# Vision tower on one core: other tiles for side stages, four max products in a clump inside the expert stage, the key clear on GpSimd

**Trace summary.** How to read it: one execution, slowest core, us unless ns; L and a number is a source line. 1 busy time by engine, 2 the same in 40 slices (tenths; PEclk the granted TensorE clock), 3 DMA queues, 4 the chain that set the end, 5 groups by cost and what they waited for, 6 DMA issues and landing times.

```text
span 4009.4 us, 62395 instructions
## 1 busy us (share of the span) xinstructions
PE 3808.9 (95%) x21508; PEld 1330.0 (33%) x21508; DVE 2919.7 (73%) x5003; ACT 2586.6 (65%) x4720; POOL 858.0 (21%) x1263
## 2 busy tenths in 40 slices
PE   6989999999999999999999999999999999999896
PEld 3223333333333333333333333333333333333232
DVE  4867868678686877868677786877868677787672
ACT  0556766667666666766667666666666667666564
POOL 4122213122121312213122121312212132221211
PEclk7899999999999999999999999999999999999998
DMA  5203111222122122111222122122101212111100
GB/s 107 39 18 64 38 35 33 46 49 44 26 41 47 33 44 47 38 29 33 48 47 44 31 41 43 33 46 49 41 23 33 57 38 44 35 34 25 29 4 6
DMA packets 119067, 156.36 MB, mean 39 GB/s; under 512 B 24847, under 2 KB 66575, under 8 KB 118717
## 3 DMA queue, kind: packets, MB, share of 16 engines
q1 hardware_dynamic: 118753, 152.38, 19.0%
HBM read 120.01 MB, written 29.36 MB: 37 GB/s over the span
## 4 chain that ended last, share of the span: by engine, by line
PE 83%; ACT 6%; issue 4%; DVE 4%; SPq 2%; POOL 1%; DMA 1%; ACTq 0%; POOLq 0%; DVEq 0%
PE acc L911 24%; PE side_st L897 22%; PE nat L885 19%; PE side_st L854 3%; PE side_st L750 3%; PE side_st L727 2%; PE side_st L840 2%; ACT hidden L1067 2%; ACT prob L1095 2%; PE side_st L807 1%; DVE tile_max L1307 1%; PE side_st L772 1%; SPq L525 1%; PE side_st L780 1%; PE side_st L765 1%
## 5 line engine op out<-in xcount | busy, mean ns | idle before, releaser
L1307 DVE TENSOR_REDUCE tile_max<-nat 128x1 f32<-128x512 f32 x4096 | 2586.2, 682 | 942.8 <-PE nat L885 908.5
L1095 ACT ACTIVATE prob<-side_st 128x512 f32<-128x512 f32 x4096 | 2205.0, 600 | 1276.6 <-PE side_st L897 1244.3
L897 PE MATMUL side_st<-q_rows,k_rows 99*128 99x512 bf16 x4096 | 1563.2, 384 | 24.1 <-ACT prob L1095 11.3
L885 PE MATMUL nat<-k_rows,q_rows 96*128 96x512 bf16 x4096 | 1532.3, 385 | 31.7 <-DVE tile_max L1307 25.3
L911 PE MATMUL acc<-prob,v_padded 128*32 128x512 f32 x8192 | 1095.9, 607 | 14.5 <-ACT prob L1095 13.6
L897 PEld LDWEIGHTS side_st<-q_rows,k_rows 99*128 99x128 bf16 x4096 | 398.7, 98 | 1190.6 <-ACT prob L1095 790.4
L885 PEld LDWEIGHTS nat<-k_rows,q_rows 96*128 96x128 bf16 x4096 | 400.8, 98 | 510.0 <-DVE tile_max L1307 278.1
L1468 POOL TENSOR_SCALAR max_parts<-neg_max 128x16 bf16<-128x16 f32 x128 | 26.3, 205 | 1853.4 <-DVE neg_max L1314 1853.3
L911 PEld LDWEIGHTS acc<-prob,v_padded 128*32 128x32 f32 x8192 | 162.3, 108 | 377.3 <-ACT prob L1095 214.9
L840 PE MATMUL side_st<-ln_rows,w 64*128 64x512 f32 x512 | 139.5, 622 | 28.7 <-ACT hidden L1067 23.2
L1393 POOL TENSOR_SCALAR ln_s<-ln_s 128x8 f32<-128x8 f32 x64 | 12.9, 202 | 673.0 <-DVE ln_s L1199 669.4
(11 more groups left out here) (126 smaller groups left out, 2001.5 us busy)
## 6 DMA issues: line engine op xcount, KB each, us to landing
q_rows<-q_scratch SPq DMA_DIRECT2D x576, 64.0 KB
k_rows<-k_scratch SPq DMA_DIRECT2D x192, 192.0 KB
x_rows<-in_x SPq DMA_DIRECT2D x62, 512.0 KB, 6.4
q_scratch<-hidden SPq DMA_DIRECT2D x32, 384.0 KB
k_scratch<-hidden SPq DMA_DIRECT2D x96, 128.0 KB
group_weights<-in_routed SPq DMA_DIRECT2D x64, 129.0 KB, 2.1
q_rows<-max_rows SPq DMA_DIRECT2D x512, 3.0 KB
out_h<-out_rows SPq DMA_DIRECT2D x16, 256.0 KB, 2.1
```

What stands on the lines that cost most here:

```text
L885: eng.matmul(NAT[use % len(NAT)][:, :], QA[u][0:K_NAT, h, c:c + P], KA[u][0:K_NAT, h, kh * 512:kh * 512 + 512], start=True, stop=True)\
L897: eng.matmul(RING[TILE_BANK[n0 + n]][:, :], KA[u][0:K_ALL, h, t * P:t * P + P], QA[u][0:K_ALL, h, half * 512:half * 512 + 512], start=True ...
L1095: eng.activation(prob[:, n % TILES, :], RING[TILE_BANK[n0 + n]][:, :], ACT.Exp).then_inc(exp_done, 1)
L1307: eng.tensor_reduce(mx[:, q % 2, j // 8, j % 8 // 2, j % 2:j % 2 + 1], NAT[use % len(NAT)][:, :], AX.X, ALU.max).then_inc(nat_free, 1)
```

**Starting point.**

| what | value |
|---|---|
| median of three runs | 4012.2 us |
| the profiled execution's own time | 4011.17 us |
| its span | 4009.4 us |
| mean granted clock of TensorE | 0.982 |
| PE busy | 3808.9 us (95%) |
| DVE busy | 2919.7 us (73%) |
| ACT busy | 2586.6 us (65%) |
| POOL busy | 858.0 us (21%) |
| PE in the chain of waits | 83% |
| PE before L840 (`FW`), waiting for ACT `hidden` | 23.2 us in 16 waits |
| key clear on DVE, L1182 | 2 of 3472 ns |
| 1600 to 1850 us: PE / DVE / ACT busy | 243.74 / 188.24 / 170.12 us |
| 220 to 230 us: PE busy, granted clock | 6.05 us, 0.66 |
| 3710 to 3720 us: PE busy, granted clock | 6.88 us, 0.83 |
| 3800 to 3810 us: PE busy, granted clock | 6.12 us, 0.66 |

**Reference program.**

```python
h = _L0_tok_ref(x, W)                      # (16, 1024, 64)
h = h + _L0_attn_ref(_layernorm(h), ...)   # 8 heads of width 8, bias of a 7-periodic table
h = h + _L0_ffn_ref(_layernorm(h), ...)    # one routed expert of 16 per 256 tokens, 2 layers
h = h + _L1_attn_ref(_layernorm(h), ...)   # 8 heads of width 8
h = h + _L1_ffn_ref(_layernorm(h), ...)
# attention, per head
attn = softmax(q @ k.T * scale + bias)
out = attn @ v
# last net
mask = one_hot(top_k(x @ Wg + bg, 2)).sum(-2)            # 2 of 8 experts for each token
h = gelu(einsum('td,edh->teh', x, W1) + b1)
y = einsum('teh,ehd->ted', h, W2) + b2
out = einsum('ted,te->td', y, mask)
```

**Change tried.** Five things are done. (1) Around `FW`, `max_tiles` gives other tiles to the max products: four of them are issued after the second expert of `FW`, and in the twelve tiles that follow the lead falls back, one tile in three having no such product; VectorE and GpSimd follow the same list. (2) The side stages of the middle part move by minus one to plus seven tiles, the embedding's by one. (3) In the two short lists stages move by one to three tiles, and the 24 loads of `RL` are put at single tiles in two groups of twelve, where all were at one. (4) The next to last pair's short list starts at tile 132 (135 before), the middle list at 135 (133 before). (5) The two clears of `KA` are on GpSimd, where they were on VectorE. In the pairs 0 and 14 the SyncE stages are also given their tile number.

```diff
+AHEAD = 4
...
-                                (20, "LN2", "a"), (21, "BO"), (29, "TR", "a"), (33, "H1"), (38, "L0"),
-                                (44, "L1"), (49, "WO"), (56, "LN1", "1"), (62, "LN2", "1"),
-                                (71, "TR", "1"), (77, "QK", 1), (80, "QV", 1)):
+                                (20, "LN2", "a"), (21, "BO"), (29, "TR", "a"), (32, "H1"), (37, "L0"),
+                                (43, "L1"), (49, "WO"), (56, "LN1", "1"), (62, "LN2", "1"),
+                                (71, "TR", "1"), (76, "QK", 1), (85, "QV", 1)):
...
-                                (42, "TR", "1"), (44, "QK", 1), (46, "QV", 1), (54, "SCR", 1),
-                                (54, "VC", 1), (58, "RL", 1)):
-            put(n + dn, name, b, *more, every=0 if name in ("SCR", "RL") else 2)
+                                (43, "TR", "1"), (46, "QK", 1), (49, "QV", 1), (55, "SCR", 1),
+                                (55, "VC", 1)):
+            put(n + dn, name, b, *more, every=0 if name == "SCR" else 2)
+        for k, part in enumerate(side_parts([("RL", b, 1)])):
+            at[n + (58 + k if k < 4 * PARTS else 73 + k)].append(part)
...
-        put(97, "TOKB", r + 2)
-        put(102, "TOKC", r + 2)
-        put(105, "LN1", r + 2, "0")
+        put(98, "TOKB", r + 2)
+        put(103, "TOKC", r + 2)
+        put(106, "LN1", r + 2, "0")
...
-            short_middle_of(r + 1, 135)
+            short_middle_of(r + 1, 132)
         else:
-            middle_of(r + 1, 133)
+            middle_of(r + 1, 135)
...
+def max_tiles(side, n):
+    def extra(m):
+        for slot in range(m, max(m - 3 * AHEAD, -1), -1):
+            if any(x[0] == "FW" for x in side.get(slot, ())):
+                return AHEAD - (m - slot) // 3
+        return 0
+    return range(n + SUPER + LEAD + (extra(n - 1) if n else 0), n + SUPER + LEAD + extra(n) + 1)
...
                             side_stage(stage, found[n, k],
-                                       n0 + n if kind == "first" or kind == "pair" and 0 < it < B - 2 else 0)
+                                       n0 + n if kind in ("first", "pair") else 0)
...
                         mm.then_inc(fw_ready, 1)
+                        for where in between if e == 1 else ():
+                            nat(*where)
...
+                    tiles = max_tiles(side, n)
+                    between = [(kind, it, n0, m) for m in tiles[:-1]]
...
-                            side_stage(stage, found[n, k], n0 + n, n)
-                    ahead = n + SUPER + LEAD
-                    q = ahead // SUPER
+                            side_stage(stage, found[n, k], n0 + n, n, between)
...
-                    if kind != "last" or q < SUPERS:
-                        nat(kind, it, n0, ahead)
+                    for m in tiles[len(between):]:
+                        if kind != "last" or m < ATTN:
+                            nat(kind, it, n0, m)
...
-                if name == "ZK":
-                    eng.wait_ge(st_ready, ATTN if b == 1 else ATTN * (2 * B - 2))
-                    eng.memset(KA[b][64:K_MAX, :, :], 0.0).then_inc(keys_clear, 1)
...
+                if name == "ZK":
+                    alone(eng.wait_ge(st_ready, ATTN if b == 1 else ATTN * (2 * B - 2)))
+                    alone(eng.wait_ge(wc_ready, n["WCA"]))
+                    eng.memset(KA[b][64:K_MAX, :, :], 0.0).then_inc(keys_clear, 1)
+                    alone(eng.wait_ge(keys_clear, 1 if b == 1 else 2))
```

More of the change, by code:

```diff
@@ L736, in tok_block, with side_stage @@
                 return mm
-            def side_stage(stage, n, tile, slot):
+            def side_stage(stage, n, tile, slot, between=()):
                 name, b, k, is_last, *more = stage
@@ L1179, in side_stage @@
                 name, b, k, is_last, *more = stage
-                if name == "ZK":
-                    eng.wait_ge(st_ready, ATTN if b == 1 else ATTN * (2 * B - 2))
-                    eng.memset(KA[b][64:K_MAX, :, :], 0.0).then_inc(keys_clear, 1)
-                elif name == "TOKC":
+                if name == "TOKC":
                     eng.wait_ge(ho0, at(b))
@@ L1334, in body @@
                         ins.then_inc(s_late, 1)
[L1335 to L1340, removed]
+                    for m in max_tiles(side, n):
+                        if kind != "last" or m < ATTN:
+                            reduce_tile(n0, m)
+                            if m % SUPER == SUPER - 1:
+                                super_max(n0, m // SUPER)
                     for k, stage in enumerate(side[n]):
@@ L1386, in side_stage @@
                     return
-                if name == "LN1":
+                if name == "ZK":
[3 more added lines that the diff above has]
+                    alone(eng.wait_ge(keys_clear, 1 if b == 1 else 2))
+                elif name == "LN1":
                     src = {"0": h0n, "a": h0c, "1": h1n, "m": h1c}[more[0]]
@@ L1485, in body @@
                         eng.wait_ge(s_rest, N_SET[s_rest])
[L1486 to L1489, removed]
+                    for m in max_tiles(side, n):
+                        if m % SUPER == SUPER - 1 and (kind != "last" or m < ATTN):
+                            split_max(n0, m // SUPER)
                     for k, stage in enumerate(side[n]):
```

**Outcome.** Faster: a run takes 1.2% less time than it did.

The changed kernel takes 3963.11 us (four runs, 3961.68 to 3964.45), where the kernel before takes 4012.28 us in the runs beside it: 49.2 us less, a ratio of 0.9882 with a 95% interval of 0.9871 to 0.9894. The forecast was 3978 us, with a range of 3948 to 4004 us.

A forecast was written before the change was run, and what follows sets the result against it. The prediction took TensorE to bound the kernel, so that only its idle time could be gained. Its terms, 13 us (clump), 7 us (middle rounds) and 14 us (ends), summed to 34 us, giving 3978 us, range 3948 to 4004 us.

The forecast's parts named there:

- TensorE sets the time: Middle round: TensorE busy 243.74 of 250 us, so only its idle some 6 us a round, more at the ends, can be gained.
- The clump: Expert stage: four max products fit TensorE's 1.49 us idle gap behind the first Gelu, gaining 13 us over 15 items.
- The moved stages of a middle round: Middle rounds: a later list start mostly covers 0.8 us waits behind v_natural in 14 rounds; 7 us net.
- The ends: Both ends of the run: key clears on GpSimd, spread loads halving two waits, low-clock stretches shortened a little; 14 us.
- The way to end slower: Spread loads or later QV and TR stages arrive late, TensorE waiting some 3 us more in 14 rounds; about 4020 us.

**Why the prediction was right, and which of its terms were off.**

The main cause of the gain of 49.2 us is idle time of TensorE that the change fills or removes, in two places: 15.0 us by four max products issued into the gap of the expert stage (with these put back at their own tiles the kernel took 3978.12 us against 3963.11 us), and about 30 us in the first and the next to last pair, which the trace shows shorter by 19.5 and 10.2 us.

- **That TensorE sets the time, and only its idle time can be gained: right.** It was busy 243.74 of 250 us in a middle round before, 244.69 after. Nothing was computed less; the span fell by 47.9 us and PE's busy time by only 12.9 us. That fits the mean granted clock, 0.982 before and 0.985 after: over the spans some 72 and 59 us of full-clock time lost, 13 us apart.
- **The clump, predicted 13 us: right in mechanism, measured 15.0 us.** TensorE had idled 1.49 us in each expert stage, waiting for the first Gelu, in front of which ScalarE loads its table (1.28 us in the trace). The Trainium skill, "ScalarE activation tables: per-element evaluation and per-set limits", section "What a function is on this engine", puts two functions in different sets one load of 1283 ns apart; the trace agrees. The changed stage takes 11.66 us from its first matmul to the next score product, as before, with four more products in it, and the later tiles save 4 x 0.22 us. The prediction had 0.21 us for each. The Trainium skill, "TensorE: Matmul & The Clock Gate", section "Wait — 56ns, not 53.3ns?", measures 215.7 ns from start to start at 512 columns; the trace's 0.22 us agrees. The missing 0.16 us a stage stands some eleven tiles later, where a max product had waited for VectorE; that the earlier reduces removed this wait was not shown apart. With the same four products issued behind the last expert instead, the kernel took 3983.44 us and a middle round 239.6 us, against 3978.12 us and 239.4 us with none moved: what pays is where TensorE issues them, not that VectorE gets them early.
- **The moved stages of a middle round, predicted 7 us: wrong, measured nothing in a round.** The prediction counted the wait of 0.8 us for `v_natural` in 14 rounds as a gain. It does go, 10.8 us in all, and 10.1 us of waits for `hidden` and 5.0 us for `tile_max` in the middle rounds with it, but the waits for `prob` grow by 16.1 us in the products with the values and by 4.6 us in the score products, and those of the attention output's transposes by 10.7 us. With the old middle list back the middle round took 238.3 us, the same, and the kernel 3966.32 us, inside the interval. On this full engine the waits taken away at some tiles were met again at others.
- **The ends, predicted 14 us: right in mechanism for the key clears and the loads, too small by half.** The first and the next to last pair gained 19.5 + 10.2 us. Three things were missed in the sum. First, the clock: between 200 and 350 us the granted clock was 0.92 before and is 0.98 now, so up to 12.0 us of full-clock time were lost there and up to 3.0 us now; the prediction counted on such stretches being "shortened a little". With the two clears of the key rows (`ZK`) back on VectorE the clock stayed at its lower level, 1.2 GHz, throughout a stretch of 10 us behind the second clear, and the kernel took 3973.49 us, 10.4 us more, where TensorE's two waits for VectorE behind the clears were 3.1 and 2.3 us. Second, the bunched loads: the prediction halved TensorE's waits of 5.8 us for the row maxima and 5.6 us for the key rows. The second only fell to 4.2 us, but with all 24 loads of query and key rows at one tile again and not held to it, TensorE waited 8.2 us for the row maxima and the kernel took 3978.18 us, 15.1 us more. Maxima of 3 KB stood behind megabytes of rows. The Trainium skill, "DMA: Bandwidth & Descriptors", section "Two DMAs through the same engine are not ordered", says that within one queue of one engine descriptors start in order; the trace agrees, with a load of x_rows behind the bunch landing 16.7 us after its issue, and after 6.4 us behind half of it. Third, the stage positions in the short lists were in no term at all: with the stages that form, split and store an item's queries, keys and values put back to their old tiles, and the second of the two lists starting three tiles later as before, the kernel took 3972.32 us, 9.2 us more (6.0 by the profiled runs). Most of what the trace shows of that is a split: GpSimd's 6.9 us split of queries and keys then comes before the split of the maxima, and TensorE waits 4.1 us for the latter. That wait, of 4.1 us, stood in the trace before.
- **The way to end slower, loads or stages late by 3 us a round: did not happen.** The longest wait for key rows is 4.2 us, once, and was 5.6 us.

The terms of the ends were too small by some 16 us and that of the clump by 2 us, and the 7 us of the middle rounds did not come. These errors partly cancel, so that the time fell only 15 us below the forecast and inside the range is in part luck. Another 1.9 us were gained in the first phase (99.0 us before, 97.1 us after). With the old middle list back it took 99.0 us again, though the list does not touch that phase, so they stay unexplained.

**What to carry to other kernels.**

Where one engine is full, look in its list for a gap that another engine's fixed cost opens (here a table load), and put work there that has free buffers and is needed later; then check that the stretch has not become longer. Do not count the waits of a full engine as gains one by one: fold a steady round over several repeats and see whether the round gets shorter. At the thin ends of a pipeline count a wait with the clock it lets fall and with the order on the queues behind it, as small urgent transfers and small urgent splits lose whole waits behind large ones that could have gone later.

**What the runs showed of the hardware.**

- A stop of TensorE of about 3 us in an already thin stretch cost nearly twice its length there: with the key clears on VectorE, in the kernel before and with them alone put back, TensorE waited 3.1 us at the first clear and took 14.03 us from tile 4 to tile 10, against 8.33 us with them on GpSimd. With them put back the granted clock was 0.50 from 220 to 225 us, against 1.00. Over the whole pair 3.9 us of the 5.7 us were left.
- The same key clear takes 3.47 us on VectorE, which writes it as 4,096 words of 4 bytes a row, and 6.92 us on GpSimd, which writes 8,192 bf16, 0.85 and 0.84 ns an element:

```profile
213.95 6.92 POOL L1404 MEMSET k_rows<- 32x8192 bf16 x1 [7.49 <-PE side_st L914]
```

The Trainium skill, "VectorE: DVE Perf Modes", section "Zero memsets can be issued as uint32 (trn2)", says that a memset takes one cycle per element whatever the type, so that zeros over shorter types are better issued as words of 4 bytes; no run here clears the keys on VectorE in bf16, so none shows what that saves. Here the slower engine is the better place: with the clears on it the kernel was 10.4 us faster, and no wait of TensorE for them shows.
